# Rows of keys broadcast to all partitions: two bytes an element in place of four

### What is the reference?

```python
h = jnp.maximum(_layernorm(x, axis=-1), 0.0)
x = x + _L0_gnn_ref(h, edge_index, ...)     # gathers by src, softmax and segment sums by dst
...
x = x + _L1_gnn_ref(h, edge_attr_128, ..., src, dst)
...
x = x + _L2_gnn_ref(h, L2_gnn_factors, src, dst, ...)
...
x = x + _L3_gnn_ref(h, edge_index, edge_weight, ...)
```

### Which lines change?

The high-part rows are stored in DRAM as bf16. The whole keys, which came straight from the int32 inputs, are read once in phase H as a [98, 2, 256] tile, cast by DVE to unsigned 16-bit integers, and written to two new DRAM tables. `Places` broadcasts from these tables into tiles of two bytes an element. The operations on `krow` and `hrow` and the type of `hot_t` (f32) stay.

```diff
@@ -2,7 +2,7 @@
 from concourse import mybir
 from contextlib import ExitStack
 
-F32, I32, BF16, F32R = mybir.dt.float32, mybir.dt.int32, mybir.dt.bfloat16, mybir.dt.float32r
+F32, I32, BF16, F32R, U16 = mybir.dt.float32, mybir.dt.int32, mybir.dt.bfloat16, mybir.dt.float32r, mybir.dt.uint16
 ALU = mybir.AluOpType
 ACT = mybir.ActivationFunctionType
 
@@ -56,14 +56,15 @@
 def tables(nc):
 
 
-    def dram(name, rows, cols):
-        return nc.dram_tensor(name, (rows, cols), F32).ap()
+    def dram(name, rows, cols, dt=F32):
+        return nc.dram_tensor(name, (rows, cols), dt).ap()
     return {
         "att": dram("t_att", NPAD, AW), "gat": dram("t_gat", NPAD, D),
         "x1": dram("t_x1", NPAD, XW), "x2": dram("t_x2", NPAD, XW), "x3": dram("t_x3", NPAD + EPAD, XW),
         "sum_dst": dram("t_sum_dst", NPAD, D), "x3e": dram("t_x3e", EPAD, D),
         "by_dst": dram("t_by_dst", SROWS, REC + D), "by_src": dram("t_by_src", SROWS, REC),
-        "factors": dram("t_factors", EPAD, D), "ptr": dram("t_ptr", 2 * P * LO, 1), "hi_src": dram("t_hi_src", 1, EPAD), "hi_dst": dram("t_hi_dst", 1, EPAD),
+        "factors": dram("t_factors", EPAD, D), "ptr": dram("t_ptr", 2 * P * LO, 1), "hi_src": dram("t_hi_src", 1, EPAD, BF16), "hi_dst": dram("t_hi_dst", 1, EPAD, BF16),
+        "key_src": dram("t_key_src", 1, EPAD, U16), "key_dst": dram("t_key_dst", 1, EPAD, U16),
     }
 
 
@@ -321,7 +322,9 @@
         incl, rowsum = ph.sb("incl", [P, 2, 2, LO]), ph.sb("rowsum", [P, 2, 2])
         psC, psB = [ph.ps(f"psC{k}", [P, 2, LO]) for k in range(2)], ph.ps("psB", [P, 512])
         HALF = TILES // 2
-        psR, hirow = ph.ps("psR", [P, 2, 2, P]), ph.sb("hirow", [P, 2, 2, P])
+        psR, hirow = ph.ps("psR", [P, 2, 2, P]), ph.sb("hirow", [P, 2, 2, P], BF16)
+        whole, narrow = ph.sb("whole", [NBLK, 2, PAIR * P], I32), ph.sb("narrow", [NBLK, 2, PAIR * P], U16)
+        lined, narrowed = ph.sem("lined"), ph.sem("narrowed")
         turned, kept = ph.sem("turned"), ph.sem("kept")
         cleared, zeroed, vec, based = (ph.sem(n) for n in ("cleared", "zeroed", "vec", "based"))
         s_hot, s_hot_a, s_squares, s_cnt = ph.step("hot", "hot_a", "squares", "cnt")
@@ -334,12 +337,17 @@
             ph.start(sp)
             for table in (t["by_dst"], t["by_src"]):
                 sp.dma_start(table[EPAD:SROWS, 0:REC], a["sentinel"]).then_inc(cleared, 16)
+            for k, row in enumerate((a["src_row"], a["dst_row"])):
+                sp.dma_start(whole[:, k], row.rearrange("o (c p) -> c (o p)", c=NBLK)).then_inc(lined, 16)
+            sp.wait_ge(narrowed, 1)
+            for k, table in enumerate((t["key_src"], t["key_dst"])):
+                sp.dma_start(table.rearrange("o (c p) -> c (o p)", c=NBLK), narrow[:, k]).then_inc(cleared, 16)
             sp.wait_ge(kept, 1)
             for k, table in enumerate((t["hi_src"], t["hi_dst"])):
                 sp.dma_start(table.rearrange("o (h c p) -> c (o h) p", h=2, p=P), hirow[0:HALF, k]).then_inc(cleared, 16)
             sp.wait_ge(pointed, 6)
             sp.dma_start(t["ptr"].rearrange("(h p l) o -> p h (l o)", h=2, p=P), jump[:, :, :]).then_inc(cleared, 16)
-            sp.wait_ge(cleared, 2 * 16 * 2 + 16)
+            sp.wait_ge(cleared, 3 * 16 * 2 + 16)
 
         @block.vector
         def _(dve):
@@ -365,6 +373,8 @@
                             last = one_hot(nc, s, k, 2, g * SLOTS + j, lo[:, b, k, j, :])
                 last.then_inc(s_hot, 1)
             pipelined(dve, [(hots, 0)], STEPS, 2)
+            dve.wait_ge(lined, 32)
+            nc.vector.tensor_copy(narrow[:, :, :], whole[:, :, :]).then_inc(narrowed, 1)
             dve.wait_ge(turned, 1)
             nc.vector.tensor_copy(hirow[0:HALF], psR[0:HALF]).then_inc(kept, 1)
             done(dve, s_cnt, STEPS - 1)
@@ -464,8 +474,8 @@
 
     def __init__(self, ph, w, a, t, s, k, table, attributes=None, by_act=False):
         self.ph, self.nc, self.w, self.s, self.k, self.table = ph, ph.nc, w, s, k, table
-        self.row, self.hi_row, self.attributes = a[("src_row", "dst_row")[k]], t[("hi_src", "hi_dst")[k]], attributes
-        self.krow, self.hrow = ph.sb("krow", [P, 4, PAIR * P], I32), ph.sb("hrow", [P, 4, PAIR * P])
+        self.row, self.hi_row, self.attributes = t[("key_src", "key_dst")[k]], t[("hi_src", "hi_dst")[k]], attributes
+        self.krow, self.hrow = ph.sb("krow", [P, 4, PAIR * P], U16), ph.sb("hrow", [P, 4, PAIR * P], BF16)
         self.hot_t = ph.sb("hot_t", [P, 2, 2, PAIR * P])
         self.hi, self.lo = ph.sb("hi", [P, 2, PAIR, LO], BF16), ph.sb("lo", [P, 2, PAIR, LO], BF16)
         self.count = ph.sb("count", [P, PAIR, 2, LO])
```

### What did one profiled run look like?

The page is one execution under the profiler, slowest core; times in us unless marked ns, Lnnn a source line. Parts: engine busy times, 40 slices in busy tenths (PEclk is TensorE's granted clock), DMA queues, the critical chain, the costliest instruction groups (busy, mean ns, idle before and its releaser), DMA issues. The chain is left out here.

```text
span 4632.1 us, 83785 instructions
## 1 busy us (share of the span) xinstructions
PE 3098.6 (67%) x16592; PEld 2364.6 (51%) x16592; DVE 3265.7 (71%) x12830; ACT 2412.5 (52%) x5694; POOL 3019.4 (65%) x2748
## 2 busy tenths in 40 slices
PE   4688855555554888886455439999999677743432
PEld 3477743222222566564334328888888555532321
DVE  6799956666665899999344437777777599955554
ACT  5799851111110677776454536666666444444444
POOL 0044447777776566666677757777777466467777
PEclk9899985555555777777666769999999899955555
DMA  2199972222321555553333315555555499932221
GB/s 24 40 306 306 308 216 75 76 82 82 82 82 47 155 154 156 154 155 119 65 65 65 70 44 151 156 149 156 153 151 157 148 274 277 249 66 65 66 68 58
DMA packets 819929, 610.48 MB, mean 132 GB/s; under 512 B 364032, under 2 KB 644991, under 8 KB 819828
## 3 DMA queue, kind: packets, MB, share of 16 engines
q1 hardware_dynamic: 744564, 486.61, 37.9%
q0 software_dynamic: 75264, 122.83, 10.0%
HBM read 343.87 MB, written 275.73 MB: 134 GB/s over the span
## 5 line engine op out<-in xcount | busy, mean ns | idle before, releaser
L1327 POOL DMA_INDIRECT F_got<-t_att,F_index x392 | 429.6, 1096 | 138.8 <-issue 106.9
L599 POOL DMA_INDIRECT t_by_dst<-A_prec,A_place x196 | 196.6, 1003 | 455.7 <-DVE A_prec L560 423.8
L1171 PE MATMUL C_psO<-k_w,C_r 128*128 128x128 f32 x3136 | 366.2, 275 | 0.0
L599 POOL DMA_INDIRECT t_by_src<-B_prec,B_place x196 | 204.5, 1043 | 238.3 <-DVE B_prec L560 206.7
L1171 PEld LDWEIGHTS C_psO<-k_w,C_r 128*128 128x128 f32 x3136 | 358.1, 192 | 0.0
L1354 POOL DMA_INDIRECT G_got<-t_x,G_index x196 | 240.6, 1227 | 141.9 <-DVE G_index L1237 94.4
L587 PE MATMUL B_psL<-B_count,B_hot_t 128*128 128x256 f32 x784 | 273.0, 483 | 34.3 <-DVE B_scr L547 34.3
L1327 POOL DMA_INDIRECT J_got<-t_x,J_index x196 | 222.4, 1135 | 106.7 <-issue 56.1
L1327 POOL DMA_INDIRECT F_got<-t_x,F_index x196 | 220.1, 1123 | 76.3 <-issue 58.8
L1517 PE MATMUL F_psZ<-F_bT,k_we 128*128 128x512 f32 x98 | 97.9, 1100 | 256.2 <-ACT F_bT L1478 256.2
L642 POOL DMA_INDIRECT C_prows<-in_factors,C_pindex x196 | 220.4, 1125 | 62.1 <-issue 44.3
(11 more groups left out here) (316 smaller groups left out, 11122.6 us busy)
## 6 DMA issues: line engine op xcount, KB each, us to landing
t_att<-A_o SPq DMA_DIRECT2D x98, 288.0 KB
t_x<-B_xo SPq DMA_DIRECT2D x98, 260.0 KB, 2.1
C_x<-t_x SPq DMA_DIRECT2D x98, 260.0 KB, 2.8
t_x<-C_xo SPq DMA_DIRECT2D x98, 260.0 KB
t_x<-C_xp SPq DMA_DIRECT2D x98, 260.0 KB, 2.5
G_xd<-t_x SPq DMA_DIRECT2D x98, 260.0 KB, 5.0
A_x<-in_x SPq DMA_DIRECT2D x98, 256.0 KB, 5.7
t_gat<-A_o SPq DMA_DIRECT2D x98, 256.0 KB
```

The source lines that it names most:

```text
L599: self.nc.gpsimd.indirect_dma_start(self.table, bass.IndirectOffsetOnAxis(ap=self.place[:, m, j:j + 1], axis=0), self.rec[:, m, j, :], Non ...
L1171: last = nc.tensor.matmul(psO[:, j * P:(j + 1) * P], r[:, b, k, j * P:(j + 1) * P], w["w2"][:, k, :], start=(k == 0), stop=(k == 3))
L1327: nc.gpsimd.indirect_dma_start(self.got[k][:, m, j, :], None, x, bass.IndirectOffsetOnAxis(ap=self.index[:, m, k, j:j + 1], axis=0), bound ...
```

### How long did it take before?

| | |
|---|---|
| time, median of 3 runs | 4606.06 us (4601.33 to 4606.48) |
| profiled execution, its own time | 4634.06 us |
| its span | 4632.1 us, 83785 instructions |
| mean granted PE clock | 0.764 |
| busy: PE, DVE, ACT, POOL | 67%, 71%, 52%, 65% |
| DMA over the span | 610.48 MB, mean 132 GB/s |
| phase A, about | 225 to 650 us of the span |
| phase B, about | 1508 to 2140 us of the span |

### Faster or slower?

Slower: a run takes 0.76% more time than it did.

The changed kernel took 4638.94 us (median of 6 runs, 4633.97 to 4646.59) against 4605.71 us before (6 runs, 4600.36 to 4607.79): 1.0076 times as long, 95% interval 1.0063 to 1.0089, and by the medians 33 us slower. Ratios and intervals here are worked out from the single runs, so they differ a little from the quotient of two medians. The two profiled executions hide the loss: the one of before took 4634 us itself, 28 us above the median of its kernel. So phases are compared, by the first and last instruction of each.

The account below looks back on a forecast made before the run. Phase A was taken as bound by DMA engines and DVE close together, with DVE setting the pace after the change. A gains about 20 us, B nothing, H costs under 1 us: 4606 - 20 + 1 = 4587 us, range 4569 to 4603.

Parts of the forecast that it names:

- two close limits: Phase A: DMA engines saturated (share 1.01 at 305 GB/s) and DVE busy 95.85 of 100 us.
- half the bytes bring the DMA work of a step from 4.41 to about 4.0 us: Phase A: 128 KB less a step, 9% of bytes moved, if packets of half the size take half the time.
- the vector engine then sets the pace: Phase A: with DMA alone down to about 4.0 us a step, DVE becomes the limit.
- The sum: Whole kernel: 4606 - 20 + 1 = 4587 us, from phase A's gain and phase H's cost.
- the vector work stays: Phase A: comparison on hrow still 369 ns, pass over krow still 342 ns.
- the strongest rival named: Phase A: comparison falls to 459 ns, 18 us more on DVE, half-size packets cost as whole; 4624 us; slower overall 0.07.
- phase B gains nothing: Phase B: DMA share 0.51, DVE busy 185 of 200 us, so fewer bytes free nothing.
- phase H costs under 1 us: Phase H: one added cast of 512 elements a partition, and small transfers that end before the last store.
- The expected gain: Phase A: together about 20 us less, from DVE's wait for x, hidden waits and a shorter drain.
- the wait on x: Phase A: DVE's idle time on the load of x, 10.3/300 of about 425 us, 15 us gained.
- hidden waits and the drain: Phase A: a few us from waits inside DVE's busy time and a shorter drain of stores at its end.

### Why was the prediction wrong?

The main cause of the measured outcome is where the row of whole keys now lies in DRAM: most likely its constant distance from the high-part row, so that the 128 packets of one row and the 128 of the other hinder each other. Phase A grew from 427.4 to 460.5 us, the 33 us by which the kernel is slower. With the key row alone moved by 4096 bytes inside its table, phase A took 416.4 us in place of 472.9 on the same chip, and the kernel 4612.19 in place of 4667.22 us. Moved by 1536 bytes it took 4614.02 us. That the place decides is shown by these. That it is the pair rests on another kernel: with every address as in the changed one, and only the load of the high parts issued at the end of the step, away from that of the keys, phase A took 440.3 us in place of 472.9.

The Trainium skill, "DMA: Bandwidth & Descriptors", section "Latency and other measured facts", tells of copies between HBM tensors whose row pitch is a large power of two: they run at down to half the rate, and a padding of 4 KiB brought the rate back. The page calls its mechanism, streams in lockstep that meet in the same memory channels, an inference. There it is the pitch of one tensor's rows, here the place of one small table, so the page bears on this case by likeness only. The runs agree in kind: with 4096 bytes 284 GB/s in 100 us of phase A, where 254 were seen without, and with 1536 bytes 283 GB/s.

Point by point:

- That phase A has two close limits, DMA engines and DVE, was right. With half the row bytes and the row moved, the DMA share was 0.92 and DVE was busy 98.83 of 100 us.
- That half the bytes bring the DMA work of a step from 4.41 to about 4.0 us was too much. The condition had been put as "if packets of half the size take half the time". The median row packet went from 46 to 27 ns, but the mean only from 72.6 to 60 ns, as the time lost above the median grew from 27 to 33 ns a packet. By the DMA share times the step, the work went from 4.4 to 4.2 us (0.89 of 4.76, the mean share of 300 to 600 us).
- That the vector engine then sets the pace was the step that failed, and it turned the sign. Its work stayed at 4.2 us a step (88.97 of 100 us busy, at 4.76 us a step). By the longer of the two works a step would still have come down to about 4.2 us, and phase A to about 415. It took 4.76 us, for a step also waits: a load is complete when the last of its 16 parts lands. The high-part row took 6.8 us to its last part in place of 5.4, x 6.3 in place of 5.5, and DVE's wait for x went from 10.3 to 30.2 us in 300. The sum had no term for that, nor for the new addresses in DRAM that both rows were given.
- That the vector work stays was right: 372 ns for the comparison on the bf16 row (369 on f32), 343 ns for the pass on uint16 keys (342 on int32). So the strongest rival named, a slower comparison with dearer packets, had the side right by chance and neither mechanism: the packets did get cheaper.
- That phase B gains nothing is neither shown nor refuted. It took 681.3 us in place of 687.1, and 681.4 when the changed kernel ran once more, but 681.6 to 687.8 in its seven variants; DVE was as busy as before (184.84 and 185.25 of 200 us).
- That phase H costs under 1 us was right: 211.5 against 211.1 us to the start of A.
- The expected gain was there to be had, but smaller. With the row moved, A took 11 us less than before (416.4 against 427.4), where 15 for the wait on x and a few more for hidden waits and the drain were forecast; the whole was by the medians 5.6 us faster than before on its chip (0.998, interval 0.9971 to 0.999). Where the other 5 us stay is not settled: the 427.4 comes from another set of runs, in which no moved kernel ran.

What stays open: which part of the memory the two rows collide in was not measured, and no run shows the tables' absolute addresses. So a bad place of the key row by itself, or against a third table, is not ruled out as a part of the loss: the kernel with the loads apart got back 33 of the 56 us that the move brought. No run moved both rows together, which would keep their distance. That four-byte rows, both from tables, took 488.1 us in phase A (95.3 ns a packet of 1024 bytes, against 72.6 with the keys from the input tensor) fits the same cause, but no such kernel was run with a row moved. The kernel in which each partition read its own copy of the rows (411.1 us in A, 33 ns a row packet) took away both the shared address and the distance, so it bounds the two together.

### What carries over to other kernels?

Fewer bytes help a DMA-bound stretch only if its packets are bound by bytes (here half the bytes brought the mean from 72.6 to 60 ns). For rows broadcast to all partitions, look at the mean against the median of their packets, and at the last of a load's parts: a tail says that some of them wait, and an experiment has to show for what. When a load is waited for, forecast the landing of its last part, and not only the sum of the work. When a change moves or resizes a table in DRAM, try it at two or three offsets before judging it; here one offset decided between 1.01 and 0.998.

### What was not expected of the hardware?

- Moving one 50 KB row table by 1536 or 4096 bytes changed a 470 us phase by 56 us.
- Halving one of two rows cost nothing or 7.5 us in phase A, halving both 33, and reading both whole from tables 61 (488.1 against 427.4).
- While such rows are slow, the DMA engines are not full in the mean (share 0.87 to 0.91) and the vector engine has idle time too (busy 88.9 of 100 us), so neither busy share points to the cause.
- The kernel before took 4605.71, 4628.44 and 4617.76 us in the median of three sets of runs, the last two on two different chips. The changed one took 4638.94 us beside the first and 4667.22 us beside the last: its loss was 33 us in one set and 49 us in the other.
